# A gated attention and mixture-of-experts block: the first group's router ahead of block 0, its top-2 tables in PSUM, its gate columns on ScalarE

### What does this kernel compute?

```python
x = x + jnp.tanh(g_xattn[0]) * _L0_xattn_ref(ctx_2048, ctx_2048, _layernorm(x, axis=-1), L0_xattn_ssm_kernel, L0_xattn_D, 8)
x = x + jnp.tanh(g_ffn[0]) * _L0_ffn_ref(_layernorm(x, axis=-1), L0_ffn_router_w, L0_ffn_router_b, L0_ffn_expert_w, L0_ffn_expert_b, L0_ffn_out_w, L0_ffn_out_b)
...
def _L0_ffn_ref(x, router_w, router_b, expert_w, expert_b, out_w, out_b):
    ...
    router_logits = jnp.einsum('bsh,he->bse', x, router_w) + router_b
    router_probs = jax.nn.softmax(router_logits, axis=-1)
    top_k_probs, top_k_indices = jax.lax.top_k(router_probs, K)
    top_k_probs = top_k_probs / jnp.sum(top_k_probs, axis=-1, keepdims=True)
    onehot = jax.nn.one_hot(top_k_indices, num_experts, dtype=x.dtype)
    gates = jnp.einsum('bsk,bske->bse', top_k_probs, onehot)
    expert_out = jax.nn.gelu(jnp.einsum('bsh,ehd->ebsd', x, expert_w) + expert_b[:, None, None, :])
    combined = jnp.einsum('bse,ebsd->bsd', gates, expert_out)
    return jnp.einsum('bsd,df->bsf', combined, out_w) + out_b
```

### What was edited?

The router logits of group 0 are now computed ahead of block 0 on TensorE, and its row transposes right behind block 0; the ScalarE copy of the logits stands ahead of its first GELU. VectorE's top-2 choice reads the logits in PSUM (in `red[1]`, with no ScalarE copy to SBUF) and keeps the top values, indices as floats and the one-hot tables in the unused half of `zbank`, also PSUM; the values are copied once to SBUF, so that most operations have one operand in each memory. The one-hot comparison is one instruction for both choices. The two gate columns, the two half gains and the scaling of the output bias go from VectorE to ScalarE. VectorE's split of the output weights and the residual of row 4 go from ahead of the choice to steps 6 and 1 of its block loop. Some waits are added where `zbank` and `red[1]` now hold tables. In the diff, declarations of semaphores are left out.

```diff
@@ -59,6 +59,7 @@
 LATE_ZTS = (10, 10, 12, 12)
 LATE_ROUTE = 13
+PROJECTION_SPLIT = 6
 MIXED = (13, 15, 19, 21, 23, 25, 29)
@@ -125,15 +126,13 @@
         qscale = sb("qscale", [P, B])
         junk = sb("junk", [P, 2 * L])
-        lg = sb("lg", [P, BG * E])
+        topi = sb("topi", [P, BG * 8], U32)
         top = sb("top", [P, BG * 8])
-        topi = sb("topi", [P, BG * 8], U32)
-        topf = sb("topf", [P, BG * 2])
         gap = sb("gap", [P, BG])
...
         gate2 = sb("gate2", [P, 2 * BG])
         eids = sb("eids", [P, E])
-        hit = sb("hit", [P, 2 * BG * E])
+        lesser_t = sb("lesser_t", [P, BG * E])
         gates_t = sb("gates_t", [P, B * E])
@@ -163,11 +162,9 @@
         lgT_sb = qT_t[0:E, 0:BG * P]
         rw = rw_t[:, :].rearrange("p (c n) -> p c n", c=C)
-        lgv = lg[:, :].rearrange("p (b e) -> p b e", b=BG)
-        topv = top[:, :].rearrange("p (b e) -> p b e", b=BG)
         topiv = topi[:, :].rearrange("p (b e) -> p b e", b=BG)
-        topfv = topf[:, :].rearrange("p (b k) -> p b k", b=BG)
-        hitv = hit[:, :].rearrange("p (k b e) -> p k b e", k=2, b=BG)
+        tops = top[:, :].rearrange("p (b e) -> p b e", b=BG)
+        lesser = lesser_t[:, :].rearrange("p (b e) -> p b e", b=BG)
         gates = gates_t[:, :].rearrange("p (b e) -> p b e", b=B)
@@ -178,6 +175,12 @@
         zbanks = (zbank, red[1])
+
+        lgv = red[1][:, 0:BG * E].rearrange("p (b e) -> p b e", b=BG)
+        routing = zbank[:, C * P:2 * C * P]
+        topv = routing[:, 0:BG * 8].rearrange("p (b e) -> p b e", b=BG)
+        topfv = routing[:, BG * 8:BG * 10].rearrange("p (k b) -> p k b", k=2)
+        hitv = routing[:, BG * 10:BG * 10 + 2 * BG * E].rearrange("p (k b e) -> p k b e", k=2, b=BG)
@@ -461,7 +465,7 @@
             for b in range(B):
                 if b == 0:
-                    pool.wait_ge(gain_terms_ready, 3)
+                    pool.wait_ge(bias_scaled, 1)
                 pool.wait_ge(z_ready, b + 1)
@@ -535,18 +539,29 @@
                 act.activation(lgT_sb[:, :], red[0][0:E, :], ACT.Copy).then_inc(logits_evacuated, 1)
-            def route_columns(g):
-
-                act.wait_ge(logit_rows_ready, g + 1)
-                if g:
-
-                    act.wait_ge(gates_ready, g)
-                act.activation(lg[:, :], red[1][:, 0:BG * E], ACT.Copy).then_inc(logit_rows_evacuated, 1)
-
-            def route_gap(g):
+            def half_gains():
+
+                act.wait_ge(tanh_ready, 1)
+                act.activation(halfg[:, 0:1], tgains[:, 1:2], ACT.Copy, scale=0.5).then_inc(half_gains_ready, 1)
+                act.activation(halfg[:, 1:2], tgains[:, 1:2], ACT.Copy, scale=-0.5).then_inc(half_gains_ready, 1)
+
+            def scale_bias():
+
+                act.wait_ge(out_bias_in, 16)
+                act.activation(obias[:, :], obias[:, :], ACT.Identity, scale=tgains[:, 1:2]).then_inc(bias_scaled, 1)
+
+            def route_gates(g):
                 act.wait_ge(gap_ready, g + 1)
                 act.activation(tgap[:, :], gap[:, :], ACT.Tanh, scale=0.5).then_inc(gap_tanh_ready, 1)
+                act.wait_ge(gap_tanh_ready, g + 1)
+                act.wait_ge(half_gains_ready, 2)
+                if g:
+
+                    act.wait_ge(gates_ready, g)
+                for k in range(2):
+                    act.activation(gate2[:, BG * k:BG * (k + 1)], tgap[:, :], ACT.Identity, scale=halfg[:, k:k + 1],
+                                   bias=halfg[:, 0:1]).then_inc(gate_pair_ready, 1)
@@ -567,6 +582,7 @@
             act.wait_ge(gains_in, 32)
             act.activation(tgains[:, :], gains[:, :], ACT.Tanh).then_inc(tanh_ready, 1)
+            half_gains()
             for i in range(2, LOADS):
@@ -591,6 +607,8 @@
                 if b == 1:
                     split_weights(3)
+            route(0)
+            scale_bias()
             projection_high()
@@ -600,13 +618,11 @@
                         split_weights(e)
                 if j == 0:
-                    route(0)
                     split_weights(len(WREL))
                 if j == 1:
+                    route_gates(0)
                     split_weights(len(WREL) + 1)
-                    route_columns(0)
                     statistics(B + BG)
-                    route_gap(0)
                 if j == LATE_ZTS[0] - 2:
@@ -617,10 +633,8 @@
                 if j == LATE_ROUTE:
                     route(1)
-                if j == LATE_ROUTE + 1:
-                    route_columns(1)
                 if j == LATE_ROUTE + 2:
-                    route_gap(1)
+                    route_gates(1)
                 for i in due(MIXED, j):
@@ -703,7 +717,7 @@
                     pe.wait_ge(logits_evacuated, 1)
                 if b == BG + 1:
-                    pe.wait_ge(logit_rows_evacuated, 1)
+                    pe.wait_ge(indices_ready, 1)
                 n = HD
@@ -722,6 +736,8 @@
                 if b >= 2:
                     pe.wait_ge(z_low_ready, b - 1)
+                if b == BG:
+                    pe.wait_ge(gates_ready, 1)
                 for c in range(C):
@@ -799,6 +815,7 @@
                 if b == 0:
                     pe.wait_ge(out_weights_low_ready, 1)
+                    pe.wait_ge(gates_ready, 2)
@@ -827,6 +844,7 @@
                 for i in due(ZTS, n):
                     z_transposed(i)
+            route_logits(0)
             for j, (b, k) in enumerate(BLOCKS):
@@ -834,8 +852,6 @@
                     z_transposed(BG + i)
                 if j == 0:
-                    route_logits(0)
-                if j == 1:
                     route_rows(0)
@@ -930,40 +946,35 @@
             def choose(g):
-                dve.wait_ge(logit_rows_evacuated, g + 1)
+                dve.wait_ge(logit_rows_ready, g + 1)
                 for b in range(BG):
                     dve.max(topv[:, b, :], lgv[:, b, :]).then_inc(tops_ready, 1)
                 dve.wait_ge(tops_ready, BG * (g + 1))
+                dve.tensor_copy(tops, topv).then_inc(tops_copied, 1)
+                dve.wait_ge(tops_copied, g + 1)
                 if g:
                     dve.wait_ge(gap_tanh_ready, g)
-                dve.tensor_tensor(gap[:, :], topv[:, :, 0], topv[:, :, 1], ALU.subtract).then_inc(gap_ready, 1)
+                dve.tensor_tensor(gap[:, :], topv[:, :, 0], tops[:, :, 1], ALU.subtract).then_inc(gap_ready, 1)
                 for b in range(BG):
-                    last = dve.max_index(topiv[:, b, :], topv[:, b, :], lgv[:, b, :])
+                    last = dve.max_index(topiv[:, b, :], tops[:, b, :], lgv[:, b, :])
                 last.then_inc(indices_ready, 1)
-                dve.wait_ge(indices_ready, 2 * g + 1)
-                dve.tensor_copy(topfv, topiv[:, :, 0:2]).then_inc(indices_ready, 1)
+                dve.wait_ge(indices_ready, 3 * g + 1)
+                dve.tensor_copy(topfv.rearrange("p k b -> p b k"), topiv[:, :, 0:2]).then_inc(indices_ready, 1)
+                dve.wait_ge(indices_ready, 3 * g + 2)
+                dve.tensor_tensor(hitv, eids[:, :].unsqueeze(1).unsqueeze(1).to_broadcast([P, 2, BG, E]),
+                                  topfv.unsqueeze(3).to_broadcast([P, 2, BG, E]),
+                                  ALU.is_equal).then_inc(indices_ready, 1)
             def weigh(g):
-                dve.wait_ge(gap_tanh_ready, g + 1)
-                dve.wait_ge(gain_terms_ready, 2)
-                dve.tensor_scalar(gate2[:, 0:BG], tgap[:, :], halfg[:, 0:1], halfg[:, 0:1], ALU.mult,
-                                  ALU.add).then_inc(gate_pair_ready, 1)
-                dve.tensor_scalar(gate2[:, BG:2 * BG], tgap[:, :], halfg[:, 1:2], halfg[:, 0:1], ALU.mult,
-                                  ALU.add).then_inc(gate_pair_ready, 1)
-                dve.wait_ge(indices_ready, 2 * g + 2)
-                for k in range(2):
-                    dve.tensor_tensor(hitv[:, k], eids[:, :].unsqueeze(1).to_broadcast([P, BG, E]),
-                                      topfv[:, :, k:k + 1].to_broadcast([P, BG, E]),
-                                      ALU.is_equal).then_inc(hits_ready, 1)
                 dve.wait_ge(gate_pair_ready, 2 * g + 2)
-                dve.wait_ge(hits_ready, 4 * g + 2)
-                for k in range(2):
-                    dve.tensor_tensor(hitv[:, k], hitv[:, k],
+                dve.wait_ge(indices_ready, 3 * g + 3)
+                for k, weighed in enumerate((hitv[:, 0], lesser)):
+                    dve.tensor_tensor(weighed, hitv[:, k],
                                       gate2[:, BG * k:BG * (k + 1)].unsqueeze(2).to_broadcast([P, BG, E]),
                                       ALU.mult).then_inc(hits_ready, 1)
-                dve.wait_ge(hits_ready, 4 * g + 4)
-                dve.tensor_tensor(gates[:, BG * g:BG * (g + 1), :], hitv[:, 0], hitv[:, 1],
+                dve.wait_ge(hits_ready, 2 * g + 2)
+                dve.tensor_tensor(gates[:, BG * g:BG * (g + 1), :], hitv[:, 0], lesser,
```

(31 more changed lines are left out.)

### What did one profiled run look like?

How to read it: one execution, slowest core, us unless ns; L and a number is a source line. 1 busy time by engine, 2 the same in 40 slices (tenths; PEclk the granted TensorE clock), 3 DMA queues, 4 the chain that set the end, 5 groups by cost and what they waited for, 6 DMA issues and landing times.

```text
span 128.5 us, 1981 instructions
## 1 busy us (share of the span) xinstructions
PE 112.0 (87%) x622; PEld 97.9 (76%) x622; DVE 100.8 (78%) x281; ACT 54.2 (42%) x133; POOL 66.8 (52%) x103
## 2 busy tenths in 40 slices
PE   4939999997969996999910799999999999999981
PEld 4929999996958995968800688887588888888970
DVE  0278599999989999999999964758679867569661
ACT  3213148343133536556500378585454343423430
POOL 2069990959999999599998007992000000000000
PEclk9995999999999999999995559999999999999999
DMA  3869999540033020020000000000000011011111
GB/s 103 244 177 260 361 349 281 173 160 3 0 82 82 5 78 7 0 82 5 0 0 0 3 0 0 0 0 0 5 0 0 0 46 36 0 41 46 41 68 57
DMA packets 9916, 8.97 MB, mean 70 GB/s; under 512 B 1290, under 2 KB 9906, under 8 KB 9906
## 3 DMA queue, kind: packets, MB, share of 16 engines
q1 hardware_dynamic: 8530, 7.80, 20.0%
q10 hardware_dynamic: 1376, 1.05, 2.8%
HBM read 7.77 MB, written 1.07 MB: 69 GB/s over the span
## 4 chain that ended last, share of the span: by engine, by line
PE 44%; POOL 21%; DMA 14%; DVE 8%; SPq 6%; ACT 2%; issue 2%; DVEq 0%; POOLq 0%
PE ring L767 11%; PE ring L769 11%; PE ring L768 10%; DMA rwlast<-in_L_ffn_router_w 5%; POOL ctx_t L407 5%; POOL w_lo_t L413 5%; POOL kv_t L359 4%; POOL kv_t L362 3%; POOL ctx_t L406 3%; DMA kpad_dram<-mix_t 3%; DMA ctx_t<-in_L_ffn_expert_w 3%; SPq L320 2%; DMA dcol<-in_L_xattn_D 2%; SPq L315 2%; DVE gate L950 2%
## 5 line engine op out<-in xcount | busy, mean ns | idle before, releaser
L767 PE MATMUL ring<-w_hi_t,zT_hi_t 128*128 128x512 f32 (+1 forms) x66 | 27.7, 420 | 6.7 <-DVE mix_t L993 6.7
L993 DVE SCALAR_TENSOR_TENSOR mix_t<-ring,gates_t,mix_t 128x256 f32<-128x256 f32 x55 | 26.4, 483 | 7.8 <-ACT ring L556 6.4
L556 ACT ACTIVATE ring<-ring 128x512 f32<-128x512 f32 (+1 forms) x33 | 18.8, 569 | 19.1 <-PE ring L769 19.1
L769 PE MATMUL ring<-w_hi_t,zT_lo_t 128*128 128x512 f32 (+1 forms) x66 | 26.2, 397 | 0.0
L768 PE MATMUL ring<-w_lo_t,zT_hi_t 128*128 128x512 f32 (+1 forms) x66 | 26.1, 395 | 0.0
L767 PEld LDWEIGHTS ring<-w_hi_t,zT_hi_t 128*128 128x128 f32 x66 | 13.0, 196 | 9.0 <-DVE mix_t L993 6.9
L690 PE MATMUL ring<-kv_t,toep_t 128*128 128x192 f32 x64 | 16.3, 337 | 1.4 <-POOL kv_t L362 1.4
L359 POOL TENSOR_TENSOR kv_t<-ctxT_t 128x256 f32<-128x256 f32 x23 | 14.5, 632 | 5.1 <-ACT ctxT_t L482 5.1
L691 PE MATMUL ring<-kv_t,toep_t 128*128 128x192 f32 x64 | 15.7, 328 | 0.0
L692 PE MATMUL ring<-kv_t,toep_t 128*128 128x192 f32 x64 | 15.6, 326 | 0.0
L769 PEld LDWEIGHTS ring<-w_hi_t,zT_lo_t 128*128 128x128 f32 x66 | 12.8, 194 | 2.8
(11 more groups left out here) (114 smaller groups left out, 197.9 us busy)
## 6 DMA issues: line engine op xcount, KB each, us to landing
ctx_t<-in_L_ffn_expert_w SPq DMA_DIRECT2D x8, 256.0 KB, 3.0
toep_t<-kpad_dram SPq DMA_DIRECT2D x3, 512.0 KB, 6.2
wlast_t<-in_L_ffn_expert_w SPq DMA_DIRECT2D x1, 1024.0 KB, 9.8
out<-x_t SPq DMA_DIRECT2D x8, 128.0 KB, 1.7
ctx_t<-in_ctx ACTq DMA_DIRECT2D x2, 256.0 KB, 2.9
x_t<-in_x ACTq DMA_DIRECT2D x2, 256.0 KB, 4.3
ctx_t<-in_ctx SPq DMA_DIRECT2D x2, 256.0 KB, 4.3
x_t<-in_x SPq DMA_DIRECT2D x2, 256.0 KB, 7.3
```

What stands on the lines that cost most here:

```text
L556: act.activation(y, y, ACT.Gelu_apprx_tanh).then_inc(gelu_ready, 1)
L767: pe.matmul(y, hi, whi, start=(c == 0), stop=False)
L769: last = pe.matmul(y, lo, whi, start=False, stop=(c == C - 1))
L993: dve.scalar_tensor_tensor(out=acc, in0=ring[n % RING][:, L * e:L * (e + 1)], scalar=gate, in1=acc, op0=ALU.mult, op1=ALU.add).then_inc(mi ...
```

### How long did it take before?

| | before |
|---|---|
| time, median of 3 runs | 129.73 us (128.84 to 130.03) |
| span of the profiled execution | 128.5 us |
| TensorE (PE) busy | 112.0 us, 87% |
| VectorE (DVE) busy | 100.8 us, 78% |
| ScalarE (ACT) busy | 54.2 us, 42% |
| GpSimd (POOL) busy | 66.8 us, 52% |
| mean granted TensorE clock | 0.947 |
| DMA, mean over the span | 70 GB/s |

### What was predicted before the run?

The bound was taken to be TensorE's wait with four full ring buffers until VectorE, with late gates, frees one. 129.7 - 6.7 - 3.0 + 1.35 + 0.5 = about 121.9 us, range 120.2 to 124.6 us.

### Did it help?

The kernel now needs 6.1% less time.

| | before | after |
|---|---|---|
| time, median | 129.69 us (128.84 to 130.03, 4 runs) | 121.79 us (121.43 to 122.89, 4 runs) |
| span of the profiled execution | 128.5 us | 119.8 us |
| time of the profiled execution | not on record | 121.62 us |
| mean granted TensorE clock | 0.947 | 0.996 |
| TensorE busy | 112.0 us | 108.2 us |

The ratio of after to before is 0.939, with a 95% interval of 0.934 to 0.944. Every ratio in this document is formed only from executions within 1.5% of the shortest one of their kernel. The two spans differ by 8.7 us and the medians by 7.9 us. The profiled execution of before seems to be a long one of its kernel: in later executions of the same kernel that have both numbers, the span is 1.8 us under the time (127.3 us beside 129.04 us), so that a span of 128.5 us stands for an estimated 130.3 us.

What follows compares the result with a forecast made beforehand.

Steps and rivals of the forecast that it cites:

- The cause of the late gates: VectorE's choice: tiny operations wholly in SBUF end with the GpSimd operation beside them, 2.38 us against 0.41 with a PSUM operand.
- The time of the gates: End of VectorE's choice for group 0: first gates estimated at about 63 us instead of 70.3.
- The idle time: TensorE standing with its four ring buffers full until VectorE has the gates: all of it goes, minus 6.7 us.
- The clock: TensorE's granted clock of 0.50 and 0.58 after its stall: stays up instead, minus 3.0 us.
- The wait ahead of the logits: TensorE before the router logits: they need row 3's low half, with block 0 now behind them, plus 1.35 us.
- The 0.5 us for small new waits: Allowance for small new waits, such as the output-weight split meeting GpSimd inside the loop: plus 0.5 us.
- The other side: Rival: PSUM operands don't spare VectorE the GpSimd wait, gates stay near 70 us, early wait added; 131.1 us, slower 0.03.
- the ring: TensorE's four ring buffers, freed by VectorE once gates exist; claimed free in time after the change, minus 6.7 us.

### Why was the prediction right?

The prediction gave 121.9 us, with a range of 120.2 to 124.6 us; 121.79 us was measured. The main cause of the outcome is that the choice's tables lie in PSUM, so that VectorE's tiny operations no longer wait for the GpSimd operation beside them. With only the tables put back in SBUF and the rest of the change kept, the kernel took 129.17 us, a ratio of 1.001 (0.995 to 1.006) to the kernel before. The other way round, with the tables moved to PSUM and the order and the gate columns left as before, three executions of five took 121.29 to 122.39 us, a ratio of 0.937 (0.927 to 0.947), as short as the whole change; the two others took 124.91 and 125.11 us.

- The cause of the late gates. The prediction read it from two rows: a 128x4 scaling wholly in SBUF took 2.38 us and ended with a 2.34 us GpSimd operation, and a residual add with one operand in PSUM took 0.41 us beside another. It held on both sides. In the changed kernel no single operation of the choice takes over 0.23 us beside GpSimd; in the kernel before, with GpSimd held back until the gates were there and the tables still in SBUF, the scaling took 0.29 us and the kernel 124.68 us. The Trainium skill, page "SBUF — State Buffer", section "Who interferes with whom", says the same as a rule: the two engines share one pair of ports, held for a whole instruction, and a VectorE instruction with at most one input in SBUF and outside the two-port modes leaves it alone. This case's traces agree, with 0.16 to 0.23 us for operations that have an operand in PSUM, against 1.19 to 2.38 us for the longer ones wholly in SBUF.
- The time of the gates. The prediction estimated about 63 us instead of 70.3, without a sum; they came at 62.37 us.
- The idle time, predicted to lose all its 6.7 us. It is gone: TensorE is busy in all of 56 to 108 us.
- The clock, predicted to give back 3.0 us. The granted clock is 1.00 in each stretch from 50 to 108 us, where before it was 0.50 from 68 to 74 us and 0.58 from 74 to 78 us. For the profiled execution the term is right. For the usual one it may be somewhat large, since later executions of the kernel before have a mean clock of 0.957 to 0.973 nearly all, and that one 0.947. This may also be a reason why the spans of the two profiles differ by 8.7 us and the medians by 7.9 us; it isn't shown, since those executions have no trace.
- The wait ahead of the logits, predicted to cost 1.35 us: measured 1.20 us. With block 0 put ahead of the logits again the execution took 63.50 us from the end of row 3's low half on, instead of 64.36 us, so by one trace each the term is real, if somewhat smaller in what it costs. By the times, 120.87 us with that order and 121.79 and 122.15 us with the changed one, the two orders can't be told apart for certain: their ratios to the kernel before are 0.932 to 0.941, 0.934 to 0.944 and 0.935 to 0.951.
- The 0.5 us for small new waits, the one term that missed. TensorE has none between the logits and the tail. The output-weight split, named as one, took 1.21 us in its old place beside GpSimd and 0.68 us in its new one, where the GpSimd operation is a small one, and TensorE didn't wait for it. A new wait can cost something all the same. The one that keeps the sum for row 5 behind the index search, since both use `red[1]`, fits 2.30 us of idle time in the profiled execution of the kernel with the tables alone in PSUM, where the bias scaling still stood ahead of the choice on VectorE and took 2.34 us.
- The other side, in which an operand in PSUM spares nothing and the time is 131.1 us. It didn't come; the nearest to it is the kernel with the tables in SBUF, at 129.17 us. It lies lower since its gates came 12.67 us behind row 3's low half (69.33 - 56.66), and before 14.50 us behind it (70.25 - 55.75), and TensorE's largest wait was 4.00 us instead of 6.70 us. That wait was for the residual of row 4 and not for the ring.
- What the prediction left out of the sum. It took the gate columns off VectorE in passing, with no price. Put back on VectorE in the changed kernel, with all else kept, they took 1.33 and 2.43 us in the profiled execution, where with GpSimd at rest they take 0.29 us each, and delayed the gates to 65.88 us. TensorE waited 1.97 us, and not for the ring: the residual of row 4 stands behind block 0's additions in the changed order. The four executions took 122.04 to 126.55 us, median 125.13 us, and the shortest is as short as the changed kernel, so what the columns are worth in time stays open.

Sum for the profiled pair: -6.7 (idle) - 3.0 (clock) + 1.2 (wait ahead of the logits) = -8.5 us, beside -8.7 us measured, of which 0.3 us lie ahead of the router (row 3's low half is done at 55.44 us instead of 55.75 us). Taken from the median of 129.69 us, the same three terms give 121.2 us. So the mechanism was right, but that the forecast came within 0.1 us of the measured 121.79 us is in part luck: the 0.5 us for small waits, which didn't come, offset most of what the other terms, taken from one trace, were too large by for the medians.

### What carries over to other kernels?

When a tiny VectorE operation takes microseconds in a profile, look for a GpSimd operation that ends with it before shortening the chain; giving one operand a place in PSUM, or moving the operation to ScalarE, removes the wait, and the last such operation left can still take as long as the largest GpSimd operation. When you price a stall, look at the clock behind it too: here 3.0 us of half clock came on top of 6.7 us. It isn't always so. The clock also fell behind stalls of 4.00 us (tables back in SBUF) and 2.30 us (tables alone in PSUM), but stayed at 1.00 behind one of 2.35 us (GpSimd held back) and one of 1.97 us (columns back on VectorE). And when something is moved forward in a queue, ask what had filled the time there: the logits in front of block 0 cost 1.20 us of idle time and brought the gates no earlier.

### What did the runs show of the hardware that was not expected?

- The wait isn't paid once for a chain. With the tables in SBUF, four operations in a row met four GpSimd operations in a row, 1.99, 1.19, 1.73 and 1.26 us, although each would take about 0.2 us: both engines had their next operation ready, and each time VectorE's came second. In the profiled execution of the kernel with the columns back on VectorE its scaling is on record from 61.66 us, the GpSimd operation from 61.67 us, and yet the scaling ended at 62.99 us, with the other's 62.96 us. So the recorded start doesn't always tell which of the two is held. The Trainium skill, page "SBUF — State Buffer", section "Who interferes with whom", says that whichever issues first gets the pair; the four rows with the tables in SBUF agree, for in each the GpSimd operation is recorded first, and these two don't, if the recorded start is taken for the issue.
- Not everything that is wholly in SBUF waits. In the kernel before, the search for the maxima read SBUF and wrote it, four in 0.38 us, and the scalings of one element per partition took 0.14 us each; both ran while GpSimd did. The rows, from the timeline of the kernel before:

```profile
59.12 1.18 POOL L407 TENSOR_TENSOR ctx_t<-ctx_t,wlast_t 127x256 f32<-127x256 f32 x1
...
59.63 0.14 DVE L1032 TENSOR_SCALAR halfg<-tgains 128x1 f32<-128x1 f32 x1
...
60.26 2.44 POOL L371 TENSOR_TENSOR zq_t<-zq_t 128x1024 f32<-128x1024 f32 x1
...
61.07 0.38 DVE L935 MAX8 top<-lg 128x8 f32<-128x8 f32 x4 [0.30 <-ACT lg L544]
...
61.48 1.23 DVE L939 TENSOR_TENSOR gap<-top 128x4 f32<-128x4 f32 x1
```

- GpSimd's operations get longer too. Its product of 128x256 elements took 0.75 us at 55.00 us, while each VectorE operation had an operand in PSUM, and 1.78 us right behind that, beside VectorE's own halving in SBUF (127 partitions instead of 128):

```profile
55.00 0.75 POOL L406 TENSOR_TENSOR ctx_t<-ctx_t,wlast_t 128x256 f32<-128x256 f32 x1
...
55.67 2.89 DVE L371 TENSOR_TENSOR zq_t<-zq_t 128x1024 f32<-128x1024 f32 x2
55.70 1.78 POOL L407 TENSOR_TENSOR ctx_t<-ctx_t,wlast_t 127x256 f32<-127x256 f32 x1
```

- Two kernels had executions further apart than the others: 122.04 to 126.55 us with the columns on VectorE, 121.29 to 125.11 us with the tables alone, against 121.43 to 122.89 us and 121.83 to 122.81 us for the changed kernel. Operations wholly in SBUF on the path don't explain it by themselves: the kernel before, which has the most of them, took 128.64 to 129.56 us in seven executions and 128.71 to 130.63 us in six. The cause stays open.
